# Unread 512-column products on TensorE in the waits of the self attentions, the output stages and the experts' routing

**Trace summary.** One profiled execution on the slowest core, in us unless ns is written; L12 is line 12 of the kernel. 1 busy time (PEld: TensorE's weight loads), 2 busy tenths in 40 slices (PEclk: granted clock), 3 DMA queues, 4 the chain that ended last, 5 costly groups with the idle time before them and its releaser, 6 DMA issues. The chain is left out here.

```text
span 1885.8 us, 68279 instructions
## 1 busy us (share of the span) xinstructions
PE 1739.7 (92%) x29724; PEld 1096.8 (58%) x29724; DVE 1401.4 (74%) x2431; ACT 1244.4 (66%) x2177; POOL 581.2 (31%) x463
## 2 busy tenths in 40 slices
PE   7899999999989778799889999999999999866998
PEld 5577777777765456344446666656666665535443
DVE  2577777777752785777789889888988997366565
ACT  3377777777754284224368888888888888367343
POOL 4223222322230350566522232222222220043465
PEclk8799999999999888999989999999999999879999
DMA  4355555555510211465565556555555652030111
GB/s 160 95 133 141 144 145 149 138 143 146 135 31 0 45 27 36 124 157 141 148 110 101 107 97 104 95 107 102 101 102 101 103 100 29 2 71 4 34 40 39
DMA packets 69149, 178.42 MB, mean 95 GB/s; under 512 B 20900, under 2 KB 25124, under 8 KB 68468
## 3 DMA queue, kind: packets, MB, share of 16 engines
q1 hardware_dynamic: 67076, 171.49, 41.4%
q10 hardware_dynamic: 1776, 2.57, 0.7%
HBM read 84.45 MB, written 1.32 MB: 45 GB/s over the span
## 5 line engine op out<-in xcount | busy, mean ns | idle before, releaser
L749 ACT ACTIVATE Pb<-ps 128x512 f32<-128x512 f32 (+1 forms) x832 | 451.9, 597 | 51.4 <-PE ps L693 32.6
L716 PE MATMUL ps<-Pb,V 128*17 128x64 f32 (+1 forms) x13312 | 380.5, 248 | 0.7 <-ACT Pb L749 0.7
L828 DVE TENSOR_REDUCE MX<-ps 128x2 f32<-128x804 f32 (+1 forms) x384 | 363.8, 983 | 21.3 <-PE ps L657 19.9
L716 PEld LDWEIGHTS ps<-Pb,V 128*17 128x17 f32 (+1 forms) x13312 | 250.4, 97 | 87.1 <-issue 43.6
L830 DVE TENSOR_REDUCE MX<-ps 128x1 f32<-128x402 f32 (+1 forms) x512 | 265.9, 569 | 29.8 <-PE ps L661 23.8
L872 POOL TENSOR_TENSOR ABO<-CT 128x1601 bf16<-128x1601 f32 x43 | 123.0, 2863 | 528.6 <-DMA CT<-ctxT 528.6
L752 ACT ACTIVATE Pb<-ps 128x1024 f32<-128x1024 f32 (+1 forms) x224 | 204.6, 959 | 42.6 <-PE ps L697 40.0
L657 PE MATMUL ps<-KST,QW 50*128 50x402 bf16 (+1 forms) x1024 | 176.0, 340 | 13.2 <-DVE C L814 4.5
L693 PE MATMUL ps<-QW,KST 50*128 50x128 bf16 (+1 forms) x3328 | 165.4, 219 | 5.1 <-ACT Pb L749 2.4
L775 ACT ACTIVATE V<-ps 128x512 f32<-128x512 f32 (+1 forms) x256 | 129.5, 521 | 42.4 <-PE ps L597 40.8
L661 PE MATMUL ps<-KST,QW 96*128 96x402 bf16 (+1 forms) x512 | 148.9, 340 | 5.8 <-DVE C L814 0.5
(11 more groups left out here) (278 smaller groups left out, 3179.9 us busy)
## 6 DMA issues: line engine op xcount, KB each, us to landing
CT<-ctxT SPq DMA_DIRECT2D x43, 800.5 KB, 4.7
KST<-HL SPq DMA_DIRECT2D x320, 100.1 KB, 3.0
KST<-C SPq DMA_DIRECT2D x320, 100.1 KB, 3.0
Pb<-routed SPq DMA_DIRECT2D x44, 256.0 KB, 4.0
ABO<-ctxT SPq DMA_DIRECT2D x10, 800.5 KB, 5.6
T<-ctxT SPq DMA_DIRECT2D x10, 800.5 KB, 4.4
KST<-HL SPq DMA_DIRECT2D x128, 50.0 KB, 2.7
KST<-C SPq DMA_DIRECT2D x128, 50.0 KB, 2.7
```

Source lines behind the costliest of these rows:

```text
L716: mm = nc.tensor.matmul(ps[32 * quad:32 * quad + m, SUM, oc:oc + nh * S], V[0:n, b % 2, tile, v0:v0 + m], Pb[0:n, buffer(b, x), ti * att.W ...
L749: nc.scalar.activation(Pb[0:n, buffer(b, x), i * 512:(i + 1) * 512], score_bank(b, x, i)[0:n, :], ACT.Exp, scale=att.scale).then_inc(exps, 1)
L828: nc.vector.reduce_max(MX[:, b % 2, 2 * j:2 * j + 2], work(job)[:, :, 0:n], AX.X).then_inc(freed["dve"], 1)
```

**Starting point.**

- time, median of 3 runs: 1888.97 us (1885.73 to 1890.61)
- the profiled execution: 1887.62 us; its span 1885.8 us
- TensorE matmul busy: 1739.7 us, 92% of the span
- VectorE busy: 1401.4 us, 74%
- ScalarE busy: 1244.4 us, 66%
- GpSimd busy: 581.2 us, 31%
- TensorE clock granted, mean of the span: 0.959

**Reference program.**

```python
x = x + L0_xattn(layernorm(x), ctx)   # diagonal attention, cross attention (8 heads), feed-forward, three layernorms
x = x + L0_attn(layernorm(x))         # self attention "SA0": 16 heads, rotary, page mask
x = x + L0_ffn(layernorm(x))          # 32 experts, 6 chosen per token, in groups, and a shared expert
x = x + L1_xattn(layernorm(x), ctx)   # cross attention, 16 heads
x = x + L1_attn(layernorm(x))         # self attention "SA1": 16 heads, mask from 16 chosen tokens
x = x + L1_ffn(layernorm(x))          # eight binary trees of 255 nodes
```

**Change tried.**

`keep_busy(n, bank)` issues n matrix products of a 128 x 128 identity with 512 columns of a bf16 table. They go to a bank of PSUM whose content nothing reads, or that is overwritten before it is read. They stand in TensorE's instruction order at these places: after the rotary projections of SA0 (12, behind a wait for VectorE's rotary products), after the first pair's values (5 in SA0, 20 in SA1), after the second pair's first scores (5), in each of the four output stages after the denominators (4) and after the first spread (6), and in the experts at the third item (20, behind a wait for the turned routing weights). In sum 107 products per execution; nothing is removed.

```diff
+        def keep_busy(n, bank):
+
+            for _ in range(n):
+                nc.tensor.matmul(bank, wb("ident16"), WB[:, 0:CH], start=True, stop=True, skip_group_check=True)
@@ self_attention, TensorE
                 pe_values(0)
+                keep_busy(20 if past else 5, ps[:, 0, :])
                 eng.wait_ge(sem("ones_set"), 3)
                 eng.wait_ge(*k_stacked[0])
                 eng.wait_ge(*mask_rows)
                 pe_maxima(0)
                 pe_maxima(1)
+                keep_busy(5, ps[:, 0, :])
                 pe_shift_rows(0)
@@ attention_out, TensorE
                     pe_denominators(c)
+                keep_busy(4, hi_bank(2))
                 pe_spread(0)
+                keep_busy(6, hi_bank(2))
                 for c in range(1, NC):
                     pe_spread(c)
                     pe_projection(c - 1)
@@ moe_stage, TensorE
                 for i, (sweep, item) in enumerate(items):
+                    if i == 2:
+                        eng.wait_ge(s["weights"], 2)
+                        keep_busy(20, ps[:, 7, :])
                     for cc in range(2):
                         up(sweep, item, cc)
@@ program, before SA0
+            if role == "pe":
+                eng.wait_ge(sem("rot_sin"), NC + 1)
+                keep_busy(12, ps[:, 0, :])
             self_attention(role, eng, SA0, q_stacked, k_stacked, C, (sem("rot_rot"), 2 * NC),
```

**Effect.** New time over old: 0.9952, so close to no change.

The kernel with the change takes 1879.8 us (median of seven runs, 1876.12 to 1884.84) against 1889.37 us (median of seven, 1884.4 to 1894.45). The ratio is 0.9952 with a 95% interval of 0.9934 to 0.9970: faster by 0.3% to 0.66%, or 5.7 to 12.5 us, near the 11 us that were forecast.

A forecast was written before the change was run, and what follows sets the result against it. The prediction took TensorE at half clock after waits to lie on the path; gains of 6.8, 2.5, 2 and 1.5 us, less 1.5 for overruns, were summed to 11 us off, giving 1878 us, range 1868 to 1888.

The forecast's parts named there:

- Four output stages times 1.7 us, 6.8: In the four output stages: TensorE's clock stays up through the filled waits, gaining 1.7 us each, 6.8 us.
- The products fit the waits: Four and six products (0.8, 1.2 us) fit output-stage waits of 1.05 and 1.44 us; twenty (4 us) fit the experts' 6.27.
- The sum: All gains, less 1.5 us for products that overrun a wait: 11 us off the whole kernel.
- In the experts 2.5: Behind the experts' wait of 6.27 us: a gain of 2.5 us, half of the five slow microseconds there.
- In SA0 2, in SA1 1.5: In the self attentions: 2 us in SA0, a fifth of some nine slow, crowded microseconds, and 1.5 us in SA1.
- VectorE and GpSimd set the openings, so nothing is gained there: In the openings: VectorE and GpSimd set the pace themselves, so the added products gain nothing.
- The feared way to the other side: Clock falls anyway; products overrun output stages by about 1.5 us, openings by 2 each: about 1898 us (slower over 0.3%: 0.07).

**Why the prediction was right.**

The main cause: 512-column products in the waits of the four output stages keep TensorE at full clock there, and the first projection, which sets the pace of these stages, takes 2.0 us instead of 3.0 to 3.8. The granted clock of the four stages was 0.88, 0.78, 0.72 and 0.88 before and 1.00, 0.98, 0.93 and 1.00 after. From the end of the denominators to the end of the last projection the four stages took 60.7 us before (14.8, 15.3, 15.9, 14.7) and 53.3 after (13.1, 13.2, 13.9, 13.1), 7.4 us less. The change took 9.6 us off the medians (interval of the ratio 0.9934 to 0.9970, so 5.7 to 12.5 us). With the output stages' products alone the ratio was 0.9957 (0.9943 to 0.9972), and with all products but these it was 0.9995 (0.9982 to 1.0009). With all 107 products narrowed to one column the stages took 62.0 us in sum and the ratio was 0.9986 (0.9969 to 1.0004): it is the work that counts, by way of the clock, not the instructions. In the twelve profiled stages whose waits were empty or held one-column products the first projection took 3.0 to 3.8 us in eleven; in the sixteen with products of 512 columns it took 2.0 us in all.

The Trainium skill, "TensorE: Matmul & The Clock Gate", Part 1 (The HAM clock gate), says that half rate is the default state and that the array's activity releases it. The trace agrees: after waits of 1.05 and 1.44 us the projection took 3.78 us in the output stage of the first self attention (SA0), and with the waits filled 1.98.

Point by point:

- **"Four output stages times 1.7 us, 6.8" was right.** They gave 7.4 us (60.7 - 53.3), and 8.3 us where no denominators ran at half clock, as in the kernel with the output stages' products alone (52.4). That is more than the projection's share: in SA0's stage the spread ahead of it, too, takes 0.73 us instead of 1.24.
- **"The products fit the waits" was right at full clock, and nearly so at half.** Where the clock stayed up without any product, in the first output stage of the kernel with only the self attentions' and the experts' products, the stage took 13.1 us, as with them. Where the denominators ended at half clock, the four products took longer than their wait. The stage after the second cross attention then took 13.9 us against 13.1, so the overrun cost 0.8 us; in a second profile of the change two stages together lost 1.2. The sum had put 1.5. With only the six after the first spread it did not arise: 13.1 us in all four stages, and a ratio of 0.9963 (0.9943 to 0.9983).
- **"In the experts 2.5" had the right mechanism and was too large as far as the profiles show.** The products behind the wait now start 0.23 us apart instead of 0.40. From one routing to the next the stage took 31.7 to 31.9 us in the three profiles with the twenty products and 33.1 to 34.1 in the four without work for TensorE there, at least 1.1 us less. Whether that lasts to the stage's end is not settled: the rest, to the last addition of the experts, took 143.4, 146.2 and 144.1 us with the products and 143.3 to 144.4 without.
- **"In SA0 2, in SA1 1.5" was wrong: nothing was gained.** The prediction took a stretch of SA0 at half clock, with TensorE busy 4.57 of 5.00 us, as one in which TensorE sets the pace. In that stretch VectorE was busy 4.64 us, and in the profiles the length of SA0 does not follow the clock: at a mean clock of 0.79, 0.86 and 0.68 it took 69.8, 72.4 and 70.8 us. From the last rotary sum to the first reciprocal of the output stage, before the change, with it, and with the output stages' products alone (length, busy us of TensorE, its weight loads, VectorE, ScalarE and GpSimd, granted clock, DMA share, GB/s):

```profile
653.40:723.17 69.77, 51.98 (x1888) 39.87 (x1888) 53.44 (x101) 51.68 (x84) 33.75 (x32) 0.79 0.14 26
647.31:719.71 72.40, 53.32 (x1902) 38.36 (x1902) 51.37 (x100) 52.01 (x84) 34.64 (x33) 0.86 0.15 27
651.39:722.20 70.81, 57.41 (x1891) 43.62 (x1892) 54.20 (x101) 51.60 (x84) 33.66 (x32) 0.68 0.14 26
```

  A stretch at 0.50 with 124 products remained where 130 had been. The five products after the first values met half clock and held up the first maxima, as the timeline of TensorE after the change shows:

```profile
648.04 2.31 PE L293 MATMUL ps<-WB 128*128 128x512 bf16 x5
650.29 0.61 PE L1182 MATMUL ps<-KST,QW 51*128 51x64 bf16 x16
```

  In 2.31 us they are 0.43 us apart; the maxima's products, which before began 0.05 us after the values, begin at their end. VectorE's first maxima came 1.1 us later for it (4.3 us after the last rotary sum instead of 3.2). At the stage's end this does not show: with only the self attentions' and the experts' products SA0 took 69.4 us, against 69.8 before and 70.3 to 70.8 with products in the output stages alone. With the whole change it took 72.4 and 72.8 us in two profiles; what made it longer there is open. SA1, the second self attention, took 66.6 to 69.5 us with products in its opening and 66.4 to 69.7 without work there.
- **"VectorE and GpSimd set the openings, so nothing is gained there" was right** as far as the above shows: the products there only moved VectorE's first maxima, by 1.1 us.
- **The sum** came out near the measured time in part by luck. The output stages gave a little more than their term (7.4 to 8.3 instead of 6.8), while the experts and the self attentions, 6 us together, came to 0.05%, about 0.9 us, with an interval of -1.7 to 3.4 us. The parts as measured, 7.4 with the overruns in them and 0.9, make 8.3 us where the forecast had 11. The feared way to the other side, that the clock falls in the output stages' waits all the same, did not happen in any of the 16 stages whose waits had products of 512 columns.

What stays open: profile against profile the output stages give 7.4 us, and the medians 9.6, whose interval holds both. Other stages moved as much between the two profiles (the first 54 us took 4.4 us less, ahead of any added product, SA0 2.6 and the trees' opening 2.7 us more), and single profiles cannot tell which of that the change made.

**What to carry to other kernels.**

Where TensorE waits a microsecond or two for another engine and then sets the pace itself, at half clock, unread products that fit the wait can be worth their trouble: here 24 of them, six in each of four output stages, took 0.37% (0.17% to 0.57%) off. Look first for a stage in which the same instructions take twice as long behind a wait as later on, with hardly an idle gap between them and the stage's end; where VectorE is as busy as TensorE, as in SA0 here (53.4 and 52.0 of 69.8 us), a filled wait gave nothing, and at half clock it put off VectorE's first maxima by 1.1 us. Judge by the stage, not by the mean clock of the span: with only the self attentions' and the experts' products its median rose from 0.956 to 0.963 and the time stayed as it was (ratio 0.9995), while with the six products alone it was 0.9615 and the kernel was faster by 0.37%.

**What the hardware showed that was not expected.**

- The clock's fall is not a property of the place alone. With equal waits (1.08 and 1.44 us) the first output stage ran its first projection in 3.53 us in the kernel before and in 1.99 with no product added there, in the kernel with only the self attentions' and the experts' products. The trees' opening (from the last addition of the last output stage to the fifth tree decision) took 29.8 us in one profile of the change and 27.1 in another; ten microseconds of it ran at a mean clock of 0.66 in the one and 1.00 in the other. Such shifts in stages that no edit touched are as large as what a filled output stage is worth (1.5 to 2.2 us).
- Ten one-column products in two waits, each with its own load of 128 x 128 weights, did not hold the clock: in SA0's output stage the first projection took 3.78 us behind them.
- In SA0's denominators TensorE paused in the middle of its products with no wait that the profile shows, 0.39 us before the change and 0.82 after it (0.89 with one-column products); in the second profile of the change no such pause stands there. The cause is open.
